# Second attention: ranks, slots, staging and scatters of a block one half step sooner, scores weighed behind the slots

**Profile.** The page is one execution under the profiler, slowest core; times in us unless marked ns, Lnnn a source line. Parts: engine busy times, 40 slices in busy tenths (PEclk is TensorE's granted clock), DMA queues, the critical chain, the costliest instruction groups (busy, mean ns, idle before and its releaser), DMA issues. The chain is left out here.

```text
span 1938.6 us, 35191 instructions
## 1 busy us (share of the span) xinstructions
PE 1484.3 (77%) x11884; PEld 1174.9 (61%) x11885; DVE 1090.7 (56%) x2619; ACT 776.8 (40%) x1394; POOL 1004.0 (52%) x938
## 2 busy tenths in 40 slices
PE   6868885899879998898898985137777877777773
PEld 4557783566556776676666753126666767666662
DVE  6545553677755586777767875413232455455445
ACT  3323332556544564555645543113333333333331
POOL 4664545888631125455554566434454555555553
PEclk9989987999998999999999988658888888899886
DMA  9955343699630001111111117463444676676645
GB/s 300 280 189 157 118 145 115 190 289 302 201 109 1 2 9 67 48 56 56 50 61 47 54 64 266 144 193 118 124 133 136 200 222 218 209 218 206 187 144 177
DMA packets 193523, 281.23 MB, mean 145 GB/s; under 512 B 28515, under 2 KB 160240, under 8 KB 190582
## 3 DMA queue, kind: packets, MB, share of 16 engines
q1 hardware_dynamic: 145446, 155.12, 28.1%
q0 software_dynamic: 34560, 84.30, 12.3%
q10 hardware_dynamic: 13392, 40.11, 6.3%
HBM read 137.66 MB, written 152.25 MB: 150 GB/s over the span
## 5 line engine op out<-in xcount | busy, mean ns | idle before, releaser
L2365 POOL DMA_INDIRECT y_rows<-se_ys,se_yidx x320 | 324.9, 1015 | 315.3 <-issue 281.4
L1532 POOL DMA_INDIRECT x_slots<-wide,a_sidx x256 | 257.6, 1006 | 95.1 <-issue 70.7
L2394 PE MATMUL ps<-wide,se_hT 128*128 x640 | 188.4, 447 | 107.4 <-ACT se_hT L2445 90.8
L1519 POOL TENSOR_TENSOR flat<-flat,a_rs 128x512 f32<-128x512 f32 x64 | 70.1, 1096 | 286.2 <-DVE a_rs L2009 284.3
L2394 PEld LDWEIGHTS ps<-wide,se_hT 128*128 128x128 f32 x640 | 137.1, 225 | 132.3 <-issue 112.0
L2425 PE MATMUL ps<-w_up,se_xsT 128*128 x1280 | 171.5, 291 | 5.0 <-issue 4.3
L2425 PEld LDWEIGHTS ps<-w_up,se_xsT 128*128 128x128 f32 x1280 | 161.6, 205 | 12.3 <-issue 11.8
L2511 DVE SCALAR_TENSOR_TENSOR se_h<-ps,se_h 128x512 f32<-128x512 f32 x80 | 55.3, 692 | 201.6 <-ACT se_h L2449 180.7
L1642 PE MATMUL ps<-w_up 128*128 128x256 f32 x448 | 119.7, 418 | 31.6 <-issue 31.2
L2406 PE MATMUL ps<-ident,se_xs 128*128 128x128 f32 x640 | 91.6, 291 | 60.3 <-DMA se_xs<-x_slots 59.3
L2442 ACT COPY se_xsT<-ps 128x512 f32<-128x512 f32 x80 | 47.0, 588 | 223.7 <-PE ps L2406 112.1
(11 more groups left out here) (369 smaller groups left out, 3555.9 us busy)
## 6 DMA issues: line engine op xcount, KB each, us to landing
x_slots<-wide SPq DMA_DIRECT2D x50, 1032.0 KB, 13.8
se_xs<-x_slots SPq DMA_DIRECT2D x80, 516.0 KB
se_got<-y_rows ACTq DMA_DIRECT2D x56, 512.0 KB
wide<-x_slots SPq DMA_DIRECT2D x20, 516.0 KB
e_xr<-in_x SPq DMA_DIRECT2D x16, 512.0 KB
w_up<-in_up SPq DMA_DIRECT2D x8, 1024.0 KB
wide<-in_down SPq DMA_DIRECT2D x5, 1024.0 KB
y_rows<-se_ys,se_yidx POOLq DMA_INDIRECT x320
```

Source lines behind the costliest of these rows:

```text
L1519: pool.tensor_tensor(pn[:, m % 2].rearrange("p j h k -> p h j k"), sc[:, m % 2, :, :, 0:S], rs[:, m % 2].rearrange("p (h j) -> p h j", h=2 ...
L1532: pool.indirect_dma_start(out=x_slots, out_offset=bass.IndirectOffsetOnAxis(ap=sidx[:, r % 2, t, k_:k_ + 1], axis=0), in_=stage[:, t, k_, ...
L2365: pool.indirect_dma_start(out=y_rows, out_offset=bass.IndirectOffsetOnAxis(ap=yidx[:, (w - 2) % TR, b:b + 1], axis=0), in_=ys[:, (w - 2) % ...
L2394: last = pe.matmul(y_bank(w, side)[:, (b % 2) * D:(b % 2 + 1) * D], hT[:, b, :], w_dn[:, bass.ds(e[b], 1), :].rearrange("p o n -> p (o n)" ...
```

**Timings so far.**

- timed, median of 3: 1626.16 us (1622.63 to 1629.73)
- span of the profiled execution: 1938.6 us
- PE / PEld busy: 1484.3 us (77%) / 1174.9 us (61%)
- DVE busy: 1090.7 us (56%)
- POOL busy: 1004.0 us (52%)
- ACT busy: 776.8 us (40%)
- mean granted TensorE clock: 0.890
- POOL L1532, scatters into x_slots, x256: 257.6 us, 1006 ns each

**Reference program.**

```python
def _L0_cond2_ref(x, attn_bias, mask, g_in, null_attn_bias, null_kv, Wq, Wkv, Wo, g_out):
    xn = layernorm(x, g_in)
    q = (xn @ Wq).reshape(b, n, H, DH).transpose(0, 2, 1, 3) * scale      # H = 16, DH = 64
    kv = xn @ Wkv                                                          # one key/value head, plus a null key
    sim = jnp.einsum('bhid,bjd->bhij', q, k) + bias                        # causal and key masks
    out = jnp.einsum('bhij,bjd->bhid', softmax(sim), v)
    return layernorm(out.reshape(b, n, INNER) @ Wo, g_out)

def _L0_ffn_ref(x, ...):
    scores = jax.nn.sigmoid(xf @ router_w.T)
    sfc = scores + correction_bias                   # 64 experts in 8 groups, best 4 groups, best 8 experts
    tw = tw / (tw.sum(-1, keepdims=True) + 1e-20)    # weights of the chosen eight, times 2.5
    routed = sum over experts e: combine[:, e, None] * (relu2(xf @ up_w[e]) @ down_w[e])
    return routed + relu2(xf @ shared_up_w) @ shared_down_w

x = x + attn1(experts1(x))
x = x + ffn(cond2(x))
```

**Modification.** The ranks matmuls of a block move from the start of half step 7 to the end of half step 6; their place in the turn of the two banks stays the same. On VectorE the slots of the blocks move from age 7 to 6, the slots of rows from 8 to 7, the weighing of the scores from 6 to 8, where the first tile's staging follows it, and the staging of the four tiles from ages 9, 10, 11, 11 to 8, 9, 10, 11. The scatters start at age 9, not 10.

```diff
--- before.py
+++ after.py
@@ -1425,8 +1425,8 @@
                     (("Z", r, 0), ("Z", r, 1), ("Q", nxt, 0, 1), ("D", b - 2, 1)),
                     (("L", r), ("U", r, 0)),
                     (("U", r, 1), ("Q", nxt, 0, 2), ("Q", nxt, 0, 3), ("KV", nxt, 0)),
-                    (("U", r, 2), ("X", nxt, 1), ("U", r, 3)),
-                    (("R", r), ("Q", nxt, 1, 0), ("Q", nxt, 1, 1)))[i]
+                    (("U", r, 2), ("X", nxt, 1), ("U", r, 3), ("R", r)),
+                    (("Q", nxt, 1, 0), ("Q", nxt, 1, 1)))[i]
 
             def present(piece):
                 return (1 if piece[0] in ("Q", "KV", "X") else 0) <= piece[1] < NB
@@ -1538,8 +1538,8 @@
                     if m + 1 < M:
                         normalize(m + 1)
                     for r, age in routed(m):
-                        if 10 <= age < 10 + len(SENT_UP_TO) - 1:
-                            send(r, age - 10)
+                        if 9 <= age < 9 + len(SENT_UP_TO) - 1:
+                            send(r, age - 9)
                 for t in range(TPB):
                     pool.wait_ge(sent[t], NB * 16 * K2)
 
@@ -1738,8 +1738,8 @@
                         shared_up(b - 1, 2)
                         features(b + 1, 1)
                         shared_up(b - 1, 3)
+                        ranks(b - 1)
                     else:
-                        ranks(b - 1)
                         queries(b + 1, 1, 0)
                         queries(b + 1, 1, 1)
                     if i % 2 == 0 and 0 < m <= M:
@@ -2186,20 +2186,20 @@
                     elif age == 5:
                         choose(r, st)
                     elif age == 6:
-                        weigh(r, st)
-                    elif age == 7:
                         take_ranks(r)
                         slots_of_blocks(r, st)
-                    elif age == 8:
+                    elif age == 7:
                         slots_of_rows(r, st)
                         slot_indices(r)
+                    elif age == 8:
+                        weigh(r, st)
+                        stage_weights(r, 0, st)
                     elif age == 9:
-                        stage_weights(r, 0, st)
+                        stage_weights(r, 1, st)
                     elif age == 10:
                         add_shared(r, 0)
-                        stage_weights(r, 1, st)
+                        stage_weights(r, 2, st)
                     elif age == 11:
-                        stage_weights(r, 2, st)
                         stage_weights(r, 3, st)
 
                 st = Steps(dve, dve_step)
```

**Predicted.** The prediction took VectorE for the busiest chain, with half steps 6 and 7 ending on TensorE. Six blocks at 4.8 us gave 29 us of span, cut to 22 us for slack: 1648 us, range 1619 to 1662.

**After the run.** Change in run time: +2.4%.

The kernel with the change took 1669.44 us (median of 4, 1666.49 to 1679.68) against 1627.18 us before (median of 4). The medians lie 42.3 us apart; the ratio is put at 1.0243, with a 95% interval from 1.0194 to 1.0292, which is about 40 us more and clear of the noise.

What follows compares the result with a forecast made beforehand.

Steps and rivals of the forecast that it cites:

- The ranks' wait: End of half step 6: TensorE stands until ScalarE empties the features bank at 849.4; projection ends 3 us later, VectorE loses more.
- The delay at half step 1: Second attention, six blocks with the features piece: half step 1 begins some 4.8 us late, 29 us of span.
- Its own terms: VectorE: +4.6 us behind the ranks; slots of rows 6.3 for 3.35 in half step 7; weighing plus staging 4.3 for 6.3.
- the busiest chain: Second attention: VectorE has the busiest chain, though half steps 6 and 7 end on TensorE, with VectorE waiting 2.90 us.
- a little back in half step 3: Half step 3 loses one staging, 2.2 us, but its successor's shared-expert sum waited 1.09 us for TensorE, so little returns.
- Slack: Whole kernel: the timed run is shorter than the span and slack elsewhere takes some, so 29 us becomes 22 us.
- the same count of six: Second attention: six blocks have the features piece, so the delay of 4.8 us counts six times, 29 us.
- The other side: Half step 3: with shorter timed TensorE waits and VectorE pacing, 2.2 us over seven blocks give 15 us, 1611 us; faster 0.18.

**Why the prediction was wrong in size, though right in direction.**

The change made the kernel slower, 1669.4 us against 1627.2 (ratio 1.0243, 1.0194 to 1.0292). The forecast was slower, 1648 us, with a range of 1619 to 1662 us that did not hold the result.

The main cause: in the second attention TensorE sets the pace (busy 68.36 us of a block's 70.50 us), and the change makes it stand twice in each block and run part of the next half step at a lower clock. The parts, from one block's profile:

- 2.08 us a block: at the end of half step 6 the ranks matmuls wait for the PSUM bank that ScalarE empties last in its half step. With this move alone the kernel took 1654.2 us against 1632.8 us for the kernel before on that chip (ratio 1.0118).
- 3.64 us a block: VectorE's slots of rows (6.3 us) stand in half step 7 ahead of the shift that frees TensorE's score bank. With the ranks made the first extra piece of half step 6, so that the first wait was gone, the second wait was still 2.93 us and the kernel took 1648.4 us (ratio 1.0107). With the slots of rows, the staging and the scatters also back in their old places, it took 1630.6 us (ratio 1.0002). From there, putting only the slots of rows into half step 7 again, with the weighing behind them, brought it to 1649.2 us (ratio 1.0113).
- 2.02 us a block: after the second wait the granted clock was 0.79 over half step 0, and TensorE's busy time for the same work rose from 68.36 to 70.38 us.

Their sum, 7.74 us, is close to the 7.64 us by which a block grew. The two causes are of about equal weight: in the profiles the second attention grew by 23.7 us with the ranks alone moved to the end of half step 6, by 25.7 us with the rest of the change and the ranks at the front of that half step, and by 46.0 us with the change as it is.

Point by point:

- The ranks' wait. The prediction said that the ranks would wait for the bank that ScalarE empties last in its half step, and that VectorE would wait for them. Right: 2.08 us for TensorE, 6.25 us for VectorE.
- The delay at half step 1. The prediction put half step 1 some 4.8 us late. Its own terms, 4.6 us, then 6.3 in place of 3.35, then 4.3 in place of 6.3, add up to 5.6 us and not 4.8. Measured: +6.8 in half step 6 (14.38 against 7.56), -0.6 in half step 7, -2.6 in half step 0, together 3.7 us. The figure was of the right size, but the working was not right.
- The step that failed: the prediction took VectorE for the busiest chain, added up VectorE's work, and held that the delay at half step 1 then stays as it is, with a little back in half step 3. TensorE sets the pace (68.36 us busy of 70.50, VectorE 58.99), so what counts is what TensorE waits for. The slots of rows in half step 7 entered the sum only as VectorE's work; they make TensorE stand 3.64 us for its score bank, and that wait had no term. Half steps 0 and 3, which VectorE's work had left, became shorter (10.7 to 8.1 and 9.1 to 6.7 us), but TensorE's work then lay in the next ones: half step 1 went from 6.9 to 8.4 us, half step 2 from 8.4 to 10.1, half step 4 from 9.5 to 12.6. Half steps 1 to 4 together cost 4.0 us that the sum did not have.
- The clock. The sum had no term for it. It is 2.0 of the 7.6 us a block, and with the ranks moved alone it is what raised the loss from 2.4 us to 4.1 us in four of six blocks, where the projection took 5.39 us instead of 3.70. The page "TensorE: Matmul & The Clock Gate" of the Trainium skill, Part 1, says that the throttled clock is the default and that activity releases it; the trace of the change agrees: the granted clock was 0.50 already from 797 to 798 us, inside the 3.64 us wait, still 0.50 from 800 to 802 us, and 1.00 from 804 us, with TensorE at work since 798.4 us.
- Slack. The prediction cut 29 us to 22, because the timed run was shorter than the profile and slack elsewhere would take some. There was none to take: TensorE stands only 2.1 us in a block of before. With 7.6 us a block instead of 4.8 (6.9 us in the first of the six blocks), the same count of six gives 46 us, the measured growth of the stage.
- The basis. The profile read was of a disturbed execution, 1938.6 us against 1627.2 timed. In it VectorE, ScalarE and TensorE stood 5.2 to 6.2 us in half step 3 of most blocks, and a block took 78.7 us; profiled again it took 70.5. That standing made TensorE look like an engine with more room than it has. Yet TensorE was the busiest engine in that profile too, as the sum over the block from 856.72 us on shows (71.0 us busy against VectorE's 59.0), so the disturbance alone does not explain why VectorE was named:

```profile
882.64:896.76 14.12, 7.77 (x67) 5.66 (x65) 8.59 (x16) 3.73 (x7) 11.19 (x12) 0.76 0.27 95
...
sum 78.65, PE 70.96 PEld 52.91 DVE 58.95 ACT 43.95 POOL 41.34; mean PE 8.87 PEld 6.61 DVE 7.37 ACT 5.49 POOL 5.17
```

- The other side. The prediction's strongest case for faster was that VectorE sets the pace in half step 3 and the staging taken out of it gives 15 us. It fell. Half step 3 did become 2.5 us shorter (9.13 to 6.66), but half step 4 became 3.1 us longer (9.47 to 12.58). And with the ranks first in half step 6, the kernel took 1649.2 us (ratio 1.0113) with the staging and the scatters in their old places and 1648.4 us (ratio 1.0107) with them moved: no difference shows.
- The earlier scatters were given no term, and none shows: with them put back alone the kernel took 1674.1 us, ratio 1.0251 against 1.0243.

What stays open: in the timed runs the ratios of single parts are somewhat smaller than their profiles say (1.0107, about 17 us, against 25.7 us of the stage). The timed runs of the kernel before spread from 1619 to 1639 us, and its profiled execution, 1618.5 us, lies at the fast end. Part of such spread lies outside the second attention: the profiled execution with the ranks first and the slots of rows in their old place had a span 25.4 us longer than the kernel before (1642.2 against 1616.8), with the second attention equally long (524.7 and 524.6 us). What sets the spread is not shown.

**What to carry to other kernels.**

Write down each engine's busy share of one period of the pipeline first. Where one is near 100%, as TensorE was here with 97% of a block, it sets the pace, and a move has to be judged by what that engine will wait for. When a piece is moved earlier, ask two things of its new place: which buffer it needs and who empties that last, and what in the same engine's fixed order now stands behind it that the pacing engine waits for. And check that the profile's span is near the timed run before reading waits from it.

**What the runs showed of the hardware.**

Around short waits of TensorE the granted clock fell to half. With the whole change it fell inside the 3.64 us wait and was still 0.50 from 800 to 802 us, with TensorE at work again; with the ranks moved alone it was 0.52 over 2 us after a wait of 2.08 us.

```profile
797.00:798.00 1.00, 0.00 (x0) 0.00 (x0) 0.97 (x6) 0.00 (x0) 0.00 (x0) 0.50 0.00 0
...
800.00:802.00 2.00, 2.00 (x10) 1.60 (x6) 1.41 (x4) 1.07 (x2) 0.47 (x1) 0.50 0.00 0
...
804.00:805.00 1.00, 1.00 (x6) 0.55 (x4) 0.96 (x2) 0.37 (x1) 0.00 (x0) 1.00 0.00 0
```

These are windows of the kernel with the change: in the wait, 1.6 us after it ended, and 5.6 us after it ended.

The length of the wait alone does not tell. After the same 2.08 us wait the projection took 5.39 us in four of six blocks when the ranks were moved alone and 3.70 us in the other two, and 3.70 us in all six blocks of the kernel with the whole change. Why the blocks differ is not shown.

As an estimate from the block's sums (3.64 + 2.02), the 3.64 us wait with its clock costs this loop about 5.7 us a block.
